# The down projection of the experts as three products of high and low parts

## What was changed

The down projection of a slot was two float32 products (one for each half of the 256 activation columns). Now the activation and the down weights are both split into a part rounded to float32r and the rest, and for each half three float32r products are summed in the same bank: high by high, high by low, low by high. ScalarE rounds (a copy into a float32r tile) and VectorE subtracts, for the activation (256 columns) and for the weights (1,024 columns). The weights of slot n+1 are split behind the activation of slot n, into one of two pairs of tiles, in every slot. ScalarE and VectorE each read the weight buffer's number for that. The first slot's weights are split ahead of the loop.

```diff
@@ -1567,7 +1567,7 @@
 
 
 
-    f32, i32 = mybir.dt.float32, mybir.dt.uint32
+    f32, i32, fr = mybir.dt.float32, mybir.dt.uint32, mybir.dt.float32r
     ALU, ACT = mybir.AluOpType, mybir.ActivationFunctionType
     KC = DM // 128
     FC = FF // 128
@@ -1590,7 +1590,9 @@
         uc = sb("uc", [128, FF])
         sil = sb("sil", [128, FF])
         act_ = sb("act", [128, FF])
-        actT = sb("actT", [128, FC, 128])
+        ah, al = sb("ah", [128, FC, 128], fr), sb("al", [128, FC, 128], fr)
+        wdh = [sb(f"wdh{n}", [128, FC * DM], fr) for n in range(2)]
+        wdl = [sb(f"wdl{n}", [128, FC * DM], fr) for n in range(2)]
         ys = [sb(f"ys{n}", [128, DM]) for n in range(UN)]
         pb = lambda name: ctx.enter_context(nc.psum_tensor("ex_" + name, [128, 512], f32))
         tx, ta = pb("tx"), pb("ta")
@@ -1605,6 +1607,7 @@
         ta_full, ta_taken = sem("ta_full"), sem("ta_taken")
         gu_full, gate_ready, gu_taken, silu_ready, act_ready = (sem(n) for n in ("gu_full", "gate_ready", "gu_taken", "silu_ready", "act_ready"))
         y_full, y_ready = sem("y_full"), sem("y_ready")
+        wdh_ready, wdl_ready, ah_ready = sem("wdh_ready"), sem("wdl_ready"), sem("ah_ready")
 
         pe_turn, pool_turn, sp_turn = (sem(n) for n in ("pe_turn", "pool_turn", "sp_turn"))
 
@@ -1692,7 +1695,6 @@
                 transpose_rows(1, 3)
                 with pe.Fori(0, ITERS) as it:
                     with used(pe, it):
-                        base = weights(it * UN)
                         for n in range(UN):
                             s = it * UN + n
                             nxt = weights(s + 1)
@@ -1711,12 +1713,13 @@
                             pe.wait_ge(gathered[(n + 2) % 4], (it + (n + 2) // 4) * 16 + 16)
                             transpose_rows(n + 2, s + 4)
                             pe.wait_ge(ta_taken, s + 2)
+                            pe.wait_ge(wdl_ready, s + 1)
                             pe.wait_ge(y_ready, s + 1)
                             for c in range(FC):
-                                last = M(yb[n % 2][:], actT[:, c, :], wt[:, bass.ds(base + KC * 2 * FF + c * DM, DM)],
-                                         start=(c == 0), stop=(c == FC - 1))
+                                for a_, w_ in ((ah, wdh), (ah, wdl), (al, wdh)):
+                                    last = M(yb[n % 2][:], a_[:, c, :], w_[n % 2][:, c * DM:(c + 1) * DM],
+                                             start=(c == 0 and a_ is ah and w_ is wdh), stop=(c == FC - 1 and a_ is al))
                             last.then_inc(y_full, 1)
-                            base = nxt
 
             @block.scalar
             def _(act):
@@ -1725,6 +1728,14 @@
                 act.sem_inc(y_ready, Y_SEED)
                 act.sem_inc(sent, SENT_SEED)
 
+                def round_down(n, it):
+
+                    buf = act.value_load(slot_info[0:1, bass.ds((it * UN + n) * 4 + 2, 1)], min_val=0, max_val=WBUF - 1)
+                    base = act.snap(buf * WCOLS)
+                    act.wait_ge(w_ready[n % UN], (it + n // UN) * 16 + 16)
+                    act.wait_ge(y_full, it * UN + n - 1 + W_SEED)
+                    A.copy(wdh[n % 2][:], wt[:, bass.ds(base + KC * 2 * FF, FC * DM)]).then_inc(wdh_ready, 1)
+
                 def silu(n, s):
                     act.wait_ge(gate_ready, s + 1)
                     A.activation(sil[:], gc[:], ACT.Silu).then_inc(silu_ready, 1)
@@ -1735,6 +1746,7 @@
                     act.wait_ge(share_ready, s + 1)
                     A.activation(ys[n][:], yb[n % 2][:], ACT.Copy, scale=share[:, n:n + 1]).then_inc(y_ready, 1)
 
+                round_down(0, 0)
                 with act.Fori(0, ITERS) as it:
                     with used(act, it):
                         for n in range(UN):
@@ -1743,7 +1755,8 @@
                             if n > 0:
                                 scale_rows(n - 1, s - 1)
                             act.wait_ge(ta_full, s + 1)
-                            A.copy(actT[:].rearrange("p c t -> p (c t)"), ta[:, 0:FF]).then_inc(ta_taken, 1)
+                            A.copy(ah[:].rearrange("p c t -> p (c t)"), ta[:, 0:FF]).then_inc(ah_ready, 1)
+                            round_down(n + 1, it)
                         scale_rows(UN - 1, it * UN + UN - 1)
 
             @block.vector
@@ -1754,9 +1767,18 @@
                     dve.wait_ge(tx_full, count)
                     V.tensor_copy(xT[n % 2][:].rearrange("p k t -> p (k t)"), tx[:]).then_inc(tx_taken, 1)
 
+                def rest_of_down(n, it):
+
+                    buf = dve.value_load(slot_info[0:1, bass.ds((it * UN + n) * 4 + 2, 1)], min_val=0, max_val=WBUF - 1)
+                    base = dve.snap(buf * WCOLS)
+                    dve.wait_ge(wdh_ready, it * UN + n + 1)
+                    V.tensor_tensor(wdl[n % 2][:], wt[:, bass.ds(base + KC * 2 * FF, FC * DM)], wdh[n % 2][:].bitcast(f32),
+                                    ALU.subtract).then_inc(wdl_ready, 1)
+
                 dve.sem_inc(tx_taken, TX_SEED)
                 dve.sem_inc(gu_taken, GU_SEED)
                 take_rows(0, 1)
+                rest_of_down(0, 0)
                 with dve.Fori(0, ITERS) as it:
                     with used(dve, it):
                         for n in range(UN):
@@ -1768,6 +1790,10 @@
                             dve.wait_ge(gu_taken, s + 2)
                             dve.wait_ge(silu_ready, s + 1)
                             V.tensor_tensor(act_[:], sil[:], uc[:], ALU.mult).then_inc(act_ready, 1)
+                            dve.wait_ge(ah_ready, s + 1)
+                            V.tensor_tensor(al[:].rearrange("p c t -> p (c t)"), ta[:, 0:FF],
+                                            ah[:].rearrange("p c t -> p (c t)").bitcast(f32), ALU.subtract).then_inc(ta_taken, 1)
+                            rest_of_down(n + 1, it)
 
             @block.gpsimd
             def _(pool):
```

## What the kernel has to compute

```python
def _clamped_swiglu(x, wg, wu, wd):
    g = jnp.clip(x @ wg.T, -ALPHA, ALPHA)
    u = jnp.clip(x @ wu.T, -ALPHA, ALPHA)
    return jax.nn.silu(g) * u @ wd.T
...
# flat: 2056 tokens x 512; gate_w, up_w: 32 x 256 x 512; down_w: 32 x 512 x 256
def body(acc, xs):
    wg, wu, wd, p = xs
    return (acc + p[:, None] * _clamped_swiglu(flat, wg, wu, wd), None)
out, _ = jax.lax.scan(body, jnp.zeros_like(flat), (gate_w, up_w, down_w, probs.T))
```

## Where the time went without the edit

| | before |
|---|---|
| median of 3 runs | 1196.8 us (1195.85 to 1198.19) |
| the profiled execution | 1200.14 us, span 1198.4 us |
| TensorE matmul busy | 984.1 us (82%) |
| VectorE / ScalarE / GpSimd busy | 594.2 / 314.3 / 385.7 us |
| expert slots | 84 |
| 700 to 800 us: TensorE busy, granted clock | 97.39 of 100 us, 1.00 |
| 700 to 800 us: VectorE / ScalarE / GpSimd busy | 29.72 / 24.09 / 51.75 us |

### One profiled run, no edit

The page is one execution under the profiler, slowest core; times in us unless marked ns, Lnnn a source line. Parts: engine busy times, 40 slices in busy tenths (PEclk is TensorE's granted clock), DMA queues, the critical chain, the costliest instruction groups (busy, mean ns, idle before and its releaser), DMA issues. The chain is left out here.

```text
span 1198.4 us, 19604 instructions
## 1 busy us (share of the span) xinstructions
PE 984.1 (82%) x4768; PEld 564.3 (47%) x4786; DVE 594.2 (50%) x1624; ACT 314.3 (26%) x600; POOL 385.7 (32%) x550
## 2 busy tenths in 40 slices
PE   0544437999999997588987799999999999999994
PEld 0343437676676653333434344444444444444441
DVE  8999962666666553619894222222232223222230
ACT  2011112444454333141032122222222222222221
POOL 0000012233332110100055355455455555555544
PEclk9767658899999988698999899999999999999997
DMA  4033322222222110100141557767786887766683
GB/s 160 1 71 71 78 63 53 56 56 56 55 56 56 30 29 2 63 19 1 74 150 71 178 134 204 195 153 185 186 257 141 247 246 186 200 143 143 150 285 72
DMA packets 59409, 137.07 MB, mean 114 GB/s; under 512 B 23344, under 2 KB 25008, under 8 KB 54592
## 3 DMA queue, kind: packets, MB, share of 16 engines
q1 hardware_dynamic: 40064, 89.35, 22.5%
q0 software_dynamic: 19296, 47.10, 20.0%
HBM read 176.21 MB, written 35.70 MB: 177 GB/s over the span
## 5 line engine op out<-in xcount | busy, mean ns | idle before, releaser
L1679 PE MATMUL ex_gu<-ex_wt,ex_xT 128*128 x680 | 324.1, 599 | 17.6 <-issue 16.5
L1755 DVE COPY ex_xT<-ex_tx 128x512 f32<-128x512 f32 x85 | 58.8, 692 | 316.2 <-PE ex_tx L1670 316.2
L1679 PEld LDWEIGHTS ex_gu<-ex_wt,ex_xT 128*128 128x128 f32 x680 | 121.8, 192 | 147.9 <-issue 147.9
L1814 POOL DMA_INDIRECT out_dram<-ex_ys,ex_sidx x84 | 134.5, 1601 | 176.0 <-ACT ex_ys L1736 109.2
L1716 PE MATMUL ex_y<-ex_wt,ex_actT 128*128 x336 | 158.1, 593 | 0.0
L861 DVE CUSTOM_DVE_ANT_0 at_masked<-at_S,at_mask 128x129 f32<-128x129 f32 (+1 forms) x256 | 80.7, 352 | 68.9 <-PE at_S L547 68.6
L1781 POOL DMA_INDIRECT ex_xg<-x_rows,ex_gidx x90 | 90.5, 1006 | 73.5 <-POOL ex_gidx L1778 71.4
L337 PE MATMUL ssm_ps<-ssm_v,ssm_q 64*64 64x64 f32 x1024 | 50.4, 287 | 63.3 <-DVEq L299 63.3
L1730 ACT ACTIVATE ex_sil<-ex_gc 128x256 f32<-128x256 f32 x84 | 35.0, 417 | 209.5 <-DVE ex_gc L1766 202.6
L1736 ACT ACTIVATE ex_ys<-ex_y,ex_share 128x512 f32<-128x512 f32 x84 | 57.7, 687 | 89.1 <-PE ex_y L1716 89.1
L337 PEld LDWEIGHTS ssm_ps<-ssm_v,ssm_q 64*64 64x64 f32 x1024 | 49.1, 195 | 65.3 <-DVEq L299 65.3
(11 more groups left out here) (294 smaller groups left out, 1627.3 us busy)
## 6 DMA issues: line engine op xcount, KB each, us to landing
ex_wt<-in_wexp_dram SPq DMA_DIRECT2D x89, 1536.0 KB
at_QS<-at_qh SPq DMA_DIRECT2D x64, 128.0 KB, 2.3
x_rows<-rt_xa SPq DMA_DIRECT2D x16, 272.0 KB
at_QS<-at_ql SPq DMA_DIRECT2D x32, 128.0 KB, 2.3
out_dram<-H SPq DMA_DIRECT2D x16, 256.0 KB
ssm_rows<-ssm_c SPq DMA_DIRECT2D x7, 512.0 KB, 3.8
H<-ssm_rows SPq DMA_DIRECT2D x14, 256.0 KB
at_watt<-in_watt_dram SPq DMA_DIRECT2D x1, 1536.0 KB, 8.4
```

What stands on the lines that cost most here:

```text
L1679: last = M(gu[n % 2][:], xT[n % 2][:, kc, :], wt[:, bass.ds(base + kc * 2 * FF, 2 * FF)], start=(kc == 0), stop=(kc == KC - 1))
L1755: V.tensor_copy(xT[n % 2][:].rearrange("p k t -> p (k t)"), tx[:]).then_inc(tx_taken, 1)
L1814: P.indirect_dma_start(T["acc"], bass.IndirectOffsetOnAxis(ap=sidx[n][:], axis=0), ys[n][:], None, compute_op=ALU.add).then_inc(scattered[ ...
```

## Expected

A second loop through ScalarE and VectorE, 3.65 us against 3.67 before, was to set the slot instead of TensorE. A gain of 0.05 us a slot, 4 us in all, less about 1 us gave 1193 us, range 1181 to 1209.

## On the chip

New time over old: 1.0203, so slower.

The changed kernel takes 1222.1 us (median; 1218.7 to 1223.1), against 1197.4 us before: ratio 1.0203, 95% interval 1.018 to 1.0226. It is slower by about 25 us. The forecast was 1193 us, in a range from 1181 to 1209 us.

A forecast was written before the change was run, and what follows sets the result against it.

The forecast's parts named there:

- The prediction's sum: Expert stage, copy out of ta to next gate_up: 3.31 us of instructions plus about 0.15 and 0.19 us give 3.65 us.
- The three products save 0.32 us a slot: Down projection on TensorE: six products take 1.40 us instead of 1.72; 27 us over 84 slots if nothing else waited.
- The split makes a second loop, which sets the slot instead of TensorE: Expert stage: ta, ScalarE's copy and rounding, VectorE's subtraction and tx copy, gate_up; 3.65 us, TensorE idling about 0.3 us.
- The lengths of the four instructions in the loop, 3.31 us: ScalarE's copy of ta 0.37 us and rounding 1.03; VectorE's subtraction 1.22 and copy of tx 0.69.
- the forecast's 0.05 us: Likeliest gain per slot in the expert stage, 4 us in all.
- VectorE's overlap: VectorE's instructions in the second loop may overlap by some hundredths of a us.
- The time between them, 0.34 us: Second loop, both estimates: about 0.15 us for two hand-overs between engines, 0.19 us for a waiting TensorE's first weight load.
- Half of gate_up and the transposes stay as they were: TensorE's part of a slot before the copy out of ta, half of gate_up and two transposes, keeps its length.
- All 84 slots alike: Expert stage: the same likeliest gain of 0.05 us taken for every slot, 4 us in all.
- The strongest way to the other side: ScalarE reads its buffer number only after the copy; with hand-overs 0.15 us more than allowed, slots 0.12 us longer, 1207 us.
- 1 us lost ahead of the loop: Ahead of the expert loop: splitting the first slot's weights there loses about 1 us.

## Looking back

### Why the prediction was wrong

The main cause: the split of the down weights stands between TensorE's transposes of the activation (to ta) and VectorE's copy of the next rows (tx), which the next gate and up products (gate_up) need. That closes a loop around the slot, and in this loop ScalarE stood idle for 0.42 us at the least and 0.50 us on the mean, in every slot, to read a buffer number from a table. The prediction's sum had nothing for this. With only that read moved ahead of ScalarE's wait, the kernel took 1184.0 us instead of 1222.1, and the slot 5.67 us instead of 6.20.

- **The three products save 0.32 us a slot: right.** With the three products and the split of the activation, but no split of the weights in the loop, the slot went from 5.81 to 5.48 us and the kernel to 1169.7 us (one execution). The size is partly luck: the six products were to take 1.40 us and took 1.48, but the first of them started 0.08 us sooner behind the transposes.
- **The split makes a second loop, which sets the slot instead of TensorE: right.** TensorE waited 49.4 us, in 82 slots, for VectorE's copy of the transposed rows; before, it did so once, for 0.9 us. With the old products put back beside the split of the weights the kernel took 1225.0 us, no less than with the new ones. With VectorE copying the rows first and splitting later the slots fell to 5.48 us.
- **The lengths of the four instructions in the loop, 3.31 us: right.** The copy of ta, the rounding and the subtraction of the weights and the copy of tx took 0.37, 1.04, 1.23 and 0.68 us. (The sum of 3.65 us against 3.67 gives back 0.02 us a slot; the forecast's 0.05 us counted on VectorE's overlap, which was 0.08 us. Its 4 us gained less 1 us lost give 1194 us rather than 1193.)
- **The time between them, 0.34 us: wrong, and this turned the sign.** The sum allowed 0.15 us for two hand-overs between engines and 0.19 us for TensorE's first weight load, and put the time between ScalarE's two copies, where it reads the buffer number, at nothing. In one slot that time was 0.51 us. What had a price held: 0.15 us from ScalarE to VectorE and 0.14 us on to TensorE, less 0.08 us of overlap on VectorE. All gaps together are 0.72 us. So the stretch from the start of the copy out of ta to the next gate_up took 4.04 us, where 3.65 us were forecast and 3.67 us had been measured before.
- **Half of gate_up and the transposes stay as they were: nearly.** A gate_up that has waited took 1.82 us from its first product to the transposes (807.37 - 805.55), against 1.72 us before (807.89 - 806.17): 0.10 us more. Counted with the gaps that had a price (0.15 + 0.14 - 0.08 us), this makes 0.31 us of the 0.34 us allowed. With the 0.37 us from the point above (4.04 - 3.67) this is the 0.47 us by which that slot grew, from 5.81 to 6.28 us.
- **All 84 slots alike: not quite.** The 63 slots within a turn of the loop lost 0.38 to 0.47 us each, the slots at the end of a turn nothing: 6.69 us against 6.72. There TensorE had stood idle before (11.9 us in 18 of them), with no other engine to wait for, and this idle time is no longer seen beside the new wait.
- **The strongest way to the other side: the right mechanism, too small.** The prediction did name ScalarE's register read behind the copy, with the hand-overs at 0.15 us more than it allowed, and gave the kernel 1207 us by it. The read and its arithmetic take 0.79 to 0.96 us from the start of one copy to the start of the next in most slots, and the copy to ah (ta's high part) hides only 0.37 us of that. The trace of the kernel before holds such reads, at the head of each turn of ScalarE's loop:

```profile
L1616 ACTq TENSOR_LOAD <-slot_info x24: 273/276/845, 656.2 to 1182.8; - x24
L1616 ACTq FUSED_REGOPS  x24: 147/147/167, 656.7 to 1183.7; - x24
```

  These two take 276 + 147 ns = 0.42 us, of which the copy to ah could hide up to 0.37 us. With them in the sum, an estimate from these rows is 3.70 to 4.07 us, no shorter than the old stretch of 3.67 us.
- **1 us lost ahead of the loop: not seen.** The first slot's split ended at 670.07 us, before TensorE began the transposes (671.38 us) that VectorE copies next. The first copy out of ta came at 675.1 us, against 675.9 us before; in the traces of the four other runs it came at 673.9 to 678.1 us, so this difference says nothing by itself.

The Trainium skill, in "Advanced Engine Details and Errata", section Sequencer Loop, says that other engine instructions can be read and queued while control work runs. No run here shows that. What the trace shows is the other order: control work behind a copy that waits began only when that copy had started, 5 to 7 ns after it in all 84 slots. So here the read that stood behind the wait wasn't hidden by it.

### What to carry to other kernels

When work is put on engines with idle time, follow each engine's list in order from the new instruction to the next one that another engine waits for: here engines that were busy 32% and 60% of the span set the slot. Give register reads and address arithmetic a term in that sum, and put them ahead of the wait, where the engine stands idle anyway: this one move was worth 38 us (1222.1 to 1184.0 us). When the slots then get shorter, look at what only just kept up before, here the weights. With VectorE copying the rows ahead of the split the slots fell to 5.48 us, but the kernel only to 1191.4 us, since weights landed late seven times in its trace.

### What the hardware showed that was not expected

GpSimd slowed down beside VectorE's subtraction of the weights (1,024 columns, both inputs in SBUF). In the changed kernel, from the first slot on, its gathers took 1.26 us when they overlapped one (65 of them) and 1.01 us when they did not (20); the copies of the shares took 1.24 against 0.79 us. With VectorE copying the rows first, scatters took 1.87 against 1.59 us, the longest 2.52 us. In the kernel before, and in the run without a split of the weights in the loop, scatters took 1.60 us on the mean, with 1.82 us the longest. ScalarE's rounding of the weights, which runs close by, isn't the cause: the 110 gathers, scatters and copies of shares of the changed kernel that overlap it and not the subtraction lasted no longer than usual (0.00 us on the mean).

The Trainium skill, "SBUF — State Buffer", section Who interferes with whom, says that a VectorE instruction with two SBUF inputs contends with a GpSimd instruction that reads SBUF, as they share a read interface. The longer copies agree with it (0.79 to 1.24 us); the traces show the indirect DMA of GpSimd lengthened too (1.59 to 1.87 us).
